# Two attention layers in one software pipeline: the first two steps reordered, another rule for the PSUM banks, and the key mask as a third factor of the rotary products

**Trace summary.** The page is one execution under the profiler, slowest core; times in us unless marked ns, Lnnn a source line. Parts: engine busy times, 40 slices in busy tenths (PEclk is TensorE's granted clock), DMA queues, the critical chain, the costliest instruction groups (busy, mean ns, idle before and its releaser), DMA issues.

```text
span 590.0 us, 16442 instructions
## 1 busy us (share of the span) xinstructions
PE 536.6 (91%) x6349; PEld 452.5 (77%) x6349; DVE 466.8 (79%) x1118; ACT 409.0 (69%) x953; POOL 273.6 (46%) x305
## 2 busy tenths in 40 slices
PE   2497999999999989999999999999999999998874
PEld 1375778788878878798878878797878878797863
DVE  6463787889788878879789888889689888977883
ACT  2356675969678775869678785969678786868531
POOL 2113345456454545456354545455454646535233
PEclk9999899999999999999999999999999999999978
DMA  6778459295936677294836768294916677491000
GB/s 197 153 116 122 64 118 138 65 124 128 109 50 117 109 134 111 63 139 109 109 55 114 113 124 121 63 148 112 121 31 118 109 132 103 90 122 42 1 6 13
DMA packets 151122, 59.21 MB, mean 100 GB/s; under 512 B 83334, under 2 KB 148614, under 8 KB 151046
## 3 DMA queue, kind: packets, MB, share of 16 engines
q1 hardware_dynamic: 151046, 58.17, 59.8%
HBM read 33.23 MB, written 16.25 MB: 84 GB/s over the span
## 4 chain that ended last, share of the span: by engine, by line
PE 53%; DVE 16%; ACT 9%; DMA 7%; SPq 5%; issue 5%; POOL 5%; POOLq 0%; ACTq 0%; DVEq 0%
PE ring L716 9%; PE ring L701 6%; DVE mx L982 5%; ACT qs L844 4%; DMA qst<-feat 4%; PE ring L708 4%; PE ring L646 4%; PE ring L633 3%; PE ring L637 3%; SPq L395 2%; PE ring L672 2%; PE ring L503 2%; ACT wt L812 2%; PE ring L505 2%; PE ring L504 2%
## 5 line engine op out<-in xcount | busy, mean ns | idle before, releaser
L1131 POOL TENSOR_TENSOR pex<-pex,rsum 128x512 f32<-128x512 f32 x64 | 65.7, 1044 | 104.9 <-DVE rsum L1051 104.9
L1121 POOL TENSOR_TENSOR qs<-qs,sinT 128x512 f32<-128x512 f32 x60 | 79.1, 1331 | 52.7 <-ACT qs L844 52.3
L844 ACT COPY qs<-ring 64x512 f32<-64x512 f32 x128 | 74.4, 582 | 38.8 <-PE ring L505 31.5
L982 DVE TENSOR_REDUCE mx<-ring 128x4 f32<-128x512 f32 x128 | 82.0, 677 | 0.1
L820 ACT ACTIVATE pt<-ring 128x512 f32<-128x512 f32 x128 | 69.1, 598 | 10.5 <-PE ring L637 9.6
L701 PEld LDWEIGHTS ring<-kbd,qT 128*128 128x128 f32 x512 | 68.2, 194 | 2.2
L701 PE MATMUL ring<-kbd,qT 128*128 128x128 f32 x512 | 68.3, 277 | 0.0
L716 PE MATMUL ring<-vo,pT 128*128 128x128 f32 x512 | 65.6, 283 | 1.0 <-ACT pT L853 1.0
L716 PEld LDWEIGHTS ring<-vo,pT 128*128 128x128 f32 x512 | 62.4, 199 | 1.8 <-issue 1.4
L1034 DVE TENSOR_REDUCE mx<-ring 128x8 f32<-128x512 f32 x64 | 43.8, 685 | 19.3 <-PE ring L701 18.7
L633 PE MATMUL ring<-ident_b,window 128*128 128x512 bf16 x128 | 48.8, 382 | 10.4 <-DMA qst<-feat 10.0
(11 more groups left out here) (162 smaller groups left out, 1347.9 us busy)
## 6 DMA issues: line engine op xcount, KB each, us to landing
vo<-vpair SPq DMA_DIRECT2D x32, 256.0 KB, 4.7
qst<-stack SPq DMA_DIRECT2D x32, 192.0 KB, 6.2
kst<-stack SPq DMA_DIRECT2D x16, 384.0 KB, 9.0
qlin<-stack SPq DMA_DIRECT2D x32, 192.0 KB, 6.4
kst<-stack SPq DMA_DIRECT2D x16, 288.0 KB, 6.1
stack<-hi SPq DMA_DIRECT2D x16, 240.0 KB, 2.4
stack<-hi SPq DMA_DIRECT2D x16, 192.0 KB, 2.3
stack<-mid SPq DMA_DIRECT2D x16, 160.0 KB, 3.5
```

The costliest lines, as they stand in the source:

```text
L844: last = cp(qs[64 * e:64 * e + 64, n % 2, :], r[64 - 64 * e:128 - 64 * e, :])
L982: v.tensor_reduce(out=mx[:, j, 4 * g:4 * g + 4], in_=r.rearrange("t (h r) -> t h r", r=128), axis=AX.X, op=ALU.max).then_inc(ring_drained[ ...
L1121: g.tensor_tensor(out=part, in0=part, in1=sin, op=ALU.mult).then_inc(c_qp, 1)
L1131: g.tensor_tensor(out=pex[:, i, :].rearrange("t (h s) -> t h s", s=S), in0=pex[:, i, :].rearrange("t (h s) -> t h s", s=S), in1=rs, op=ALU ...
```

**Starting point.**

| | before |
|---|---|
| median of three runs | 590.03 us |
| lowest, highest | 588.99, 593.03 us |
| profiled execution: its own time | 591.79 us |
| profiled execution: its span | 590.0 us |
| TensorE (PE) matmul busy | 536.6 us, 91% |
| VectorE (DVE) busy | 466.8 us, 79% |
| ScalarE (ACT) busy | 409.0 us, 69% |
| GpSimd (POOL) busy | 273.6 us, 46% |
| mean granted TensorE clock | 0.987 |

**Computes.**

```python
# layer 0
xn = rmsnorm(x, norm_w)
q = (xn @ Wq).reshape(B, T_dec, H, hd)                       # H = 16, hd = 8
k, v = split((encoder_out @ Wkv).reshape(B, T_enc, 2, H, hd))
q_phi, k_phi = taylor_feature_map(q @ Wqf), taylor_feature_map(k @ Wkf)
linear_out = (q_phi @ (k_phi.T @ v)) / (q_phi @ k_phi.sum(axis=1) + EPS_DEN)
k_win, v_win = split((xn @ Wwin).reshape(B, T_dec, 2, H, hd))
allowed = (j <= i) & (j >= i - WINDOW)                       # WINDOW = 64
probs = softmax(where(allowed, q @ k_win.T * (1.0 / sqrt(hd)), min))
x1 = x + concat([linear_out, probs @ v_win]) @ Wout
# layer 1, H = 16, Dh = 64
q, k, v = x1 @ Wq, encoder_key_value @ Wk, encoder_key_value @ Wv
q, k = rope(q), rope(k)                                      # pairs times cos and sin tables
scores = where(mask, q @ k.T / sqrt(Dh), -1e9)
x = x1 + (softmax(scores) @ v) @ Wo
y = (x - mean(x)) * rsqrt(var(x) + 0.001) * ln_gamma + ln_beta
```

**Patch.**

1. Orders of steps 1 and 2. In step 1, A.mid comes before A.enc, the load of the next batch before the stack writes, and A.vw after them. In step 2 all weight items W.t0 to W.m3 come first, and P.v0 to P.v3 stand behind the first scores.
2. The loads of group 3 (layer 1's query and key weights, rotary tables, gamma, beta) are issued after step 1's DMA issues instead of before them. clear_k(1) comes after A.elo.
3. An item whose matmuls wait for another item's drain anyway (BEHIND) takes that item's bank; every other item takes the bank whose last use is oldest.
4. The masked tables coskm and sinkm are gone; the mask column is a third factor in each rotary product.

```diff
     1: items("""
-        A.xT:0 A.qk:0 A.enc:0 A.vw:0 A.rest:0 A.w0:0 A.mid:0 A.lo:0 A.emid:0 A.elo:0 A.w1:0 A.w2:0 L.load:0
-        L.norm:0 A.load:0 A.rd:0 L.xs:0"""),
+        A.xT:0 A.qk:0 A.rest:0 A.mid:0 A.enc:0 L.load:0 A.w0:0 A.lo:0 A.emid:0 A.elo:0 A.w1:0 A.w2:0 L.norm:0
+        A.vw:0 A.load:0 A.rd:0 L.xs:0"""),
     2: items("""
-        W.t0:0 W.t1:0 A.xT:0 L.load:0 W.m0:0 A.enc:0 A.emid:0 W.k:0 A.qk:0 P.v0:1 W.m1:0 W.m2:0 W.m3:0
-        P.v1:1 A.rest:0 A.elo:0 P.v2:1 B.s0:0 A.load:0 B.s1:0 A.mid:0 A.w1:0 B.s2:0 B.s3:0 B.s0:1 K.m:1
-        B.m:0 A.w0:0 B.s1:1 B.lin0:0 B.s2:1 B.lin1:0 B.s3:1 A.lo:0 A.w2:0 B.lin2:0 P.v3:1 B.m:1 B.lin3:0
...
+        W.t0:0 W.t1:0 W.m0:0 W.m1:0 A.xT:0 W.m2:0 W.m3:0 L.load:0 A.qk:0 A.enc:0 A.emid:0 A.rest:0 A.elo:0
+        B.s0:0 B.s1:0 A.load:0 A.mid:0 A.w0:0 A.w1:0 B.s2:0 B.s3:0 P.v0:1 B.s0:1 K.m:1 B.m:0 W.k:0 B.s1:1 B.lin0:0
+        P.v1:1 B.s2:1 B.lin1:0 B.s3:1 A.lo:0 A.w2:0 B.lin2:0 P.v2:1 P.v3:1 B.m:1 B.lin3:0 P.k0:0 W.q:0 B.t0:0 B.t1:0
...
+BEHIND = {"B.m": "B.s3", "B.lpv": "B.lin3", "B.pv": "B.t3", "B.cT": "B.o", "B.op": "B.cT", "B.xT": "B.op", "C.y": "C.p1"}
...
+    def bank_for(self, name, j):
+
+        ahead = (BEHIND.get(name.rstrip("'"), "") + name[len(name.rstrip("'")):], j)
+        if ahead in self.place and self.user[self.place[ahead][0]] == (self.number, ahead):
+            bank = self.place[ahead][0]
+        else:
+            bank = min(range(NRING), key=lambda n: self.used[n])
+        self.turn += 1
+        self.used[bank] = self.turn
+        self.fills[bank] += 1
+        self.user[bank] = (self.number, (name, j))
+        return bank, self.fills[bank]
...
-        n = self.host.place[name + self.mark, j]
-        return n % NRING, n // NRING + 1
+        return self.host.place[name + self.mark, j]
...
+
+            def load_late(st):
                 load(3, qs[:, :, :], w1k.rearrange("c (a n) -> c a n", a=2))
                 load(3, qT[:, 0:4, :].rearrange("c k t -> c (k t)"), w1q)
...
-                        wait(sp, k_cos, b.same(2, 0))
+                        wait(sp, k_kr, b.same(2, 0))
...
-            run_steps(sp, emit, {0: load_weights})
+            run_steps(sp, emit, {0: load_weights, 1: load_late})
...
                         pe.wait_ge(a_xs, b.at(2, 2))
-                        pe.wait_ge(in_a[p], b.same(32, 32))
...
-                v.tensor_tensor(out=pairs(dst_a), in0=pairs(src), in1=cos.broadcast_to([128, 4, 2 * HD1]), op=ALU.mult)
+                v.scalar_tensor_tensor(out=pairs(dst_a), in0=pairs(src), scalar=mcol[:, :], in1=cos.broadcast_to([128, 4, 2 * HD1]),
+                                       op0=ALU.mult, op1=ALU.mult)
...
-                    last = v.tensor_tensor(out=pairs(dst_b)[:, :, this], in0=pairs(src)[:, :, other],
-                                           in1=sin[:, :, this].broadcast_to([128, 4, HD1]), op=ALU.mult)
+                    last = v.scalar_tensor_tensor(out=pairs(dst_b)[:, :, this], in0=pairs(src)[:, :, other], scalar=mcol[:, :],
+                                                  in1=sin[:, :, this].broadcast_to([128, 4, HD1]), op0=ALU.mult, op1=ALU.mult)
...
-                            clear_k(1)
...
                         v.tensor_tensor(out=lo[:, EN], in0=erest[:, :], in1=mid[:, EN], op=ALU.subtract).then_inc(a_elo, 1)
+                        if b.first:
+                            clear_k(1)
...
-                            v.tensor_scalar(coskm[:, :], cosk[:, :], mcol[:, :], None, ALU.mult).then_inc(k_cos, 1)
-                            v.tensor_scalar(sinkm[:, :], sink[:, :], mcol[:, :], None, ALU.mult).then_inc(k_cos, 1)
-                            dve.wait_ge(k_cos, b.same(2, 2))
                             wait(dve, k_kr, b.same(2, 0))
                         dve.wait_ge(ring_filled[bank], fill)
                         one = "s (a d) -> s a d"
-                        rope(ka[:, i, :], kb[:, i, :], r, coskm[:, :].rearrange(one, a=1),
-                             sinkm[:, :].rearrange(one, a=1), ring_drained[bank])
+                        rope(ka[:, i, :], kb[:, i, :], r, cosk[:, :].rearrange(one, a=1),
+                             sink[:, :].rearrange(one, a=1), ring_drained[bank])
```

More of the change, by code:

```diff
@@ L103 @@
     1: items("""
-        A.xT:0 A.qk:0 A.enc:0 A.vw:0 A.rest:0 A.w0:0 A.mid:0 A.lo:0 A.emid:0 A.elo:0 A.w1:0 A.w2:0 L.load:0
-        L.norm:0 A.load:0 A.rd:0 L.xs:0"""),
+        A.xT:0 A.qk:0 A.rest:0 A.mid:0 A.enc:0 L.load:0 A.w0:0 A.lo:0 A.emid:0 A.elo:0 A.w1:0 A.w2:0 L.norm:0
+        A.vw:0 A.load:0 A.rd:0 L.xs:0"""),
     2: items("""
-        W.t0:0 W.t1:0 A.xT:0 L.load:0 W.m0:0 A.enc:0 A.emid:0 W.k:0 A.qk:0 P.v0:1 W.m1:0 W.m2:0 W.m3:0
-        P.v1:1 A.rest:0 A.elo:0 P.v2:1 B.s0:0 A.load:0 B.s1:0 A.mid:0 A.w1:0 B.s2:0 B.s3:0 B.s0:1 K.m:1
-        B.m:0 A.w0:0 B.s1:1 B.lin0:0 B.s2:1 B.lin1:0 B.s3:1 A.lo:0 A.w2:0 B.lin2:0 P.v3:1 B.m:1 B.lin3:0
-        P.k0:0 W.q:0 B.t0:0 B.t1:0 B.t2:0 A.rd:0 B.t3:0 P.k1:0 B.t0:1 B.t1:1 B.t2:1 P.t0:0 B.pv:0
-        B.lpv:0 B.t3:1 K.vo:1 P.t1:0 B.o:0 B.pv:1 B.norm:0 B.cT:0 B.o:1 B.norm:1 B.op:0 L.norm:1 B.cT:1
-        B.xT:0 L.xs:1 A.vw:0 B.op:1 B.xT:1"""),
+        W.t0:0 W.t1:0 W.m0:0 W.m1:0 A.xT:0 W.m2:0 W.m3:0 L.load:0 A.qk:0 A.enc:0 A.emid:0 A.rest:0 A.elo:0
+        B.s0:0 B.s1:0 A.load:0 A.mid:0 A.w0:0 A.w1:0 B.s2:0 B.s3:0 P.v0:1 B.s0:1 K.m:1 B.m:0 W.k:0 B.s1:1 B.lin0:0
+        P.v1:1 B.s2:1 B.lin1:0 B.s3:1 A.lo:0 A.w2:0 B.lin2:0 P.v2:1 P.v3:1 B.m:1 B.lin3:0 P.k0:0 W.q:0 B.t0:0 B.t1:0
+        B.t2:0 A.rd:0 B.t3:0 P.k1:0 B.t0:1 B.t1:1 B.t2:1 P.t0:0 B.pv:0 B.lpv:0 B.t3:1 K.vo:1 P.t1:0
+        B.o:0 B.pv:1 B.norm:0 B.cT:0 B.o:1 B.norm:1 B.op:0 L.norm:1 B.cT:1 B.xT:0 L.xs:1 A.vw:0 B.op:1 B.xT:1"""),
     3: items("""
@@ L184, in __init__ @@
         self.items = [x for x in self.items if stage_of(*self.own(x[0])) is not None]
[L185 to L188, removed]
+        self.turn = last.turn if last is not None else 0
+        self.used = list(last.used) if last is not None else [0] * NRING
+        self.fills = list(last.fills) if last is not None else [0] * NRING
+        self.user = list(last.user) if last is not None else [None] * NRING
+        self.place = {}
+        for x in self.items:
+            if x[0].rstrip("'") in RINGED:
+                self.place[x] = self.bank_for(*x)
+    def bank_for(self, name, j):
[9 more added lines that the diff above has]
+        return bank, self.fills[bank]
     def own(self, name):
@@ L332, in build @@
         cosk, sink = sb("cosk", [128, 2 * HD1]), sb("sink", [128, 2 * HD1])
-        coskm, sinkm = sb("coskm", [128, 2 * HD1]), sb("sinkm", [128, 2 * HD1])
         ka, kb = sb("ka", [128, 2, 512]), sb("kb", [128, 2, 512])
@@ L370, in build @@
         a_lin = [sem(f"a_lin{p}") for p in range(2)]
-        k_mrow, k_cos, k_kr = sem("k_mrow"), sem("k_cos"), sem("k_kr")
+        k_mrow, k_kr = sem("k_mrow"), sem("k_kr")
         k_vo = [sem(f"k_vo{p}") for p in range(2)]
```

**Predicted.** TensorE was taken to bound the steady part, put at zero gain; at the start 4.9 us of weight products moved, less 1.9 us lost, left 3.0 us: 590.0 - 3.0 = 587.0 us, between 582.5 and 591.0 us.

**After the run.** About level: a run takes 0.45% more time than it did.

The change made the kernel a little slower. Over 20 runs each the changed kernel took 592.79 us (589.01 to 594.42) and the kernel before 589.32 us (587.29 to 596.44); the ratio is 1.0045, with a 95% interval of 1.0026 to 1.0063, which is 2.7 us (589.3 x 0.0045). The forecast was 587.0 us.

What follows compares the result with a forecast made beforehand.

Steps and rivals of the forecast that it cites:

- 4.9 us of weight products: Start, 15 to 30 us: the new order puts the weight products of L574, 4.9 us, into TensorE's idle stretch.
- the products cost what they cost before: Start, ahead of the first scores: the weight products of L574 were counted at their old durations, 1.81 and 3.06 us.
- asking for the second batch earlier: Start: the chain waits until 24.6 us for the second batch's context; the new order asks for its load earlier; no separate size.
- the wait for the stacks' landing and the wait for the late loads: Start: scores wait for the stacks, and W.k before the second tile's scores for loads issued last; 1.9 us lost.
- P.v0 to P.v2: Start: these items only change places, from before the first scores to behind them; no size given.
- the steady part: 120 to 300 us, TensorE busy 173.81 of 180 us: other banks and a lighter VectorE win little; put at zero.
- The route to the other side: Start: late loads queue behind stack reads, W.k holds VectorE, first batch's maxima come some 5 us later; 595 us.

**Why the prediction was wrong.**

The kernel got slower by 0.45% (0.26% to 0.63%) where 3.0 us of gain were forecast. The main cause is that the layer-1 loads are issued last. With the reordered steps alone the kernel took 593.45 us, 1.0072 of the kernel before; with the same orders and the loads in front again 590.45 us, 1.0016: the late loads cost 3.3 us (1.1 to 5.5). That pair was run with the old banks and masked tables; within the whole change the loads were not put back. The traces show two routes. All eleven loads share one semaphore count, so the split of the key weights waits on VectorE for the last of them (the norm's beta, landed at 44.1 us), and behind that split stand the other maxima on VectorE and the projection of layer 1's keys on TensorE; this wait was 1.12 and 1.60 us in two profiles of the whole change and 1.35 us with the orders alone. And SyncE issues nothing else for 6 us, so the next batch's load and the stack writes go out later. The waits seen at the start are smaller than 3.3 us; how the rest arises is open. A longer wait and a fall of TensorE's clock at 217.5 us stood in two of three profiles with late loads and in none of five without, and set one profile of the whole change back by 2.4 us.

The steps of the prediction, one by one:

- That 4.9 us of weight products move into TensorE's idle stretch between 15 and 30 us: this step failed, and with it the gain. I had looked at TensorE's room alone. The products need ScalarE's copies of the transposed weights, and these stand in ScalarE's queue behind the scaling of the second batch. TensorE waited 5.41 us for them, and the products began at 27.42 us, where the second batch's transpose used to begin, which moved to 31.13 us.
- That the products cost what they cost before (1.81 + 3.06 us): they took 7.5 us (3.78 + 3.77), 236 ns each, because TensorE reached its full clock only at about 40 us. Before, the last 24 of the 32 took 128 ns each (3.06 us): TensorE changed to its full rate while they ran, as a product of 512 columns took 0.63 us just ahead of them and 0.39 us behind. The Trainium skill, TensorE: Matmul & The Clock Gate, Part 1, says that the default state is the throttled one and activity releases it. The durations agree that TensorE begins slow and ends fast; why 12.5 us of nearly unbroken matmuls came before the rise here (27.4 to 40 us), and some 8 us in the kernel before, is open.
- That asking for the second batch earlier brings it earlier: the data came earlier, but the memsets that clear the key stacks, which the change had moved behind the last split of step 1, held VectorE and with it the norm until 25.1 us, so the scaling gained 0.4 us (26.06 against 26.49 us).
- That the wait for the stacks' landing and the wait for the late loads together give back 1.9 us: this term was mis-sized. The stacks held nothing up: the first scores started even 0.6 us earlier (37.75 us against 38.33 us); the loads cost 3.3 us (1.1 to 5.5) by themselves.
- That P.v0 to P.v2, the value projections of layer 1, only change places: nothing in the times speaks against it. With the new order of step 2 alone the kernel took 590.31 us, 1.0019 (0.9991 to 1.0047). The first transposed attention tile came 2.0 us later and the first scores of layer 1 no later, but in part because a fall of the clock, seen at 59 us in all three profiles with the old order, did not come.
- That the steady part neither gains nor loses: TensorE is busy 173.78 us from 120 to 300 us, against 173.81 us, in one profile; in the other of the changed kernel the fall at 217.5 us made this part longer by some 2.4 us. The mask as third factor alone gave 0.9984 (0.9952 to 1.0016): it saved VectorE 6.0 us of table products and cost it 2.9 us in the rotary ones, and neither is seen in the time. The banks alone gave 1.0028 (0.9996 to 1.0061), which settles nothing.
- The route to the other side that I gave, late loads that hold VectorE in the split of the key weights, was one of the two that the traces show. I had put it at 595 us; the kernel came to 592.8 us. The split waited 1.1 to 1.6 us, and the first batch's last maxima were done 2.3 us later than before (46.65 against 44.39 us), not 5 us.

So the reordering gained nothing that can be seen (0.9 us lost, between 0.4 us gained and 2.4 us lost, with the loads in front), and the late loads took 3.3 us. The orders alone stand at +0.72% and the whole change at +0.45%. Whether banks and mask give some of it back, or the two numbers differ by chance, is open; their intervals (1.0043 to 1.0100 and 1.0026 to 1.0063) overlap.

**What to carry to other kernels.**

Idle time on one engine is room for work only if the other engines feed that work in time: before an item is moved into a gap, look where its inputs' copies stand in the in-order queues of the engines that make them. A load may be issued late only when nothing waits for it early, and a semaphore that counts a group of loads makes the first user wait for the last of them. To give the load that is needed first its own semaphore, or to issue the small tables after the next batch's load, would be the next things to try; no run here did. A group of loads moved to another place also moves every transfer behind it in the issuing queue. And a change of 0.5% at the start of a kernel whose executions scatter by 5 to 10 us has to be judged by many runs, since the profile of one execution said the opposite here (587.9 against 590.0 us of span). When two profiles are compared place by place, look at the clock too: a delay can seem made good only because the other profile had a fall of the clock behind it.

**What the runs showed of the hardware.**

The fall of TensorE's clock in the middle of the kernel is not settled by the program alone. Two profiles of the very same changed kernel were within 0.8 us of each other until 207 us; then one had a wait of 2.59 us for a small DMA (4 KB, the row maxima), the clock fell to 1.2 GHz for 3.4 us behind it, and it was 2.8 to 3.4 us behind from there to the end. The other waited 1.82 us there, and no fall came. Nor does the length of the wait settle it by itself: at the same place a wait of 1.95 us was followed by a fall (the reordered steps alone) and one of 1.94 us was not (the new banks alone). At 57 to 61 us TensorE waited 1.8 to 2.7 us in four profiles, and its clock fell within 2 us behind the wait in each; in the other four it waited 0.8 to 1.3 us, and the clock stayed at 2.4 GHz.

The printed granted clock also says 1.00 for the beginning of most of these profiles, where the durations are those of half rate (0.63 us for a tile that takes 0.38 us later); only the profile whose clock record began early printed the 0.50. So at the start of a trace the durations are to be trusted, not the clock's column.
